# Attention, post-norm and LoRA FFN on 8 cores: where the scaled context is written, and the order of the last Wo and first FFN blocks

## What was changed

1. The scaled context is written in bf16 over the broadcast 1/l (`rb`) and stored from there, not from `cf`. ScalarE's copy of the next context has no wait for that store any more; the load of the next 1/l has. RS goes from 5 to 4 and NM from 11 to 9.
2. The last two Wo blocks are done for token tiles 0 to 3 first, then for 4 to 7. The norm and transposes of tiles 0 to 3 move into Wo tiles 54 to 57, those of tiles 4 to 7 into the first four FFN tiles.
3. The FFN takes its column blocks in the order 6, 7, 0, 1, 2, 3, 4, 5, so it begins with the resident ones. The last 16 tiles are blocks 4 and 5; their pieces stay in the ring until they are put out (`r4`) and are not spilled.
4. A fifth weight slot `wx` takes half block 30; half block 31 goes to slot 2.

```diff
@@ constants
+OFF_WX = 180224
+OSEQ = (6, 7, 0, 1, 2, 3, 4, 5)
+NSP2 = 4
-RS = 5
-NM = 11
+RS = 4
+NM = 9
@@ tiles and ring
+def wo_tile(q):
+    if q < 48:
+        return q // 8, q % 8
+    n = q - 48
+    return 6 + n // 4 % 2, n % 4 + n // 8 * 4
+
 def ffn_tile(q):
     if q < 48:
-        return q // 8, q % 8
-    return 6 + (q - 48) % 2, (q - 48) // 2
+        return OSEQ[q // 8], q % 8
+    return OSEQ[6 + (q - 48) % 2], (q - 48) // 2
...
-    seq += [("rr", q % 8, q // 8) for q in range(48)]
-    seq += [("r2", tt, ob) for tt in range(NTT) for ob in range(NSPILL)]
+    seq += [("rr", q % 8, q // 8) for q in range(32)]
+    for tt in range(NTT):
+        seq += [("r4", tt, 4), ("r4", tt, 5)] + [("r2", tt, ob) for ob in range(NSP2)]
@@ prog_gpsimd
-            for hb in range(4, 32):
+            for hb in range(4, 30):
                 if hb % 2 == 0:
                     g.wait_ge(SM["pe_ha"], (hb - 4) // 2 + 1)
+                elif hb == 17:
+                    g.wait_ge(SM["pe_m"], 60)
                 else:
                     g.wait_ge(SM["pe_m"], 8 * ((hb - 4) // 2 + 1))
                 g.dma_start(out=wb[hb % 4]..., in_=d_wb[hb]).then_inc(SM["wb%d" % (hb % 4)], 16)
+                if hb == 27:
+                    g.wait_ge(SM["pe_t"], 64)
+                    g.wait_ge(SM["pe_h"], 2)
+                    g.dma_start(out=wx..., in_=d_wb[30]).then_inc(SM["wxd"], 16)
+            g.wait_ge(SM["pe_ha"], 14)
+            g.dma_start(out=wb[2]..., in_=d_wb[31]).then_inc(SM["wb2"], 16)
@@ prog_sync
                 if J >= 1:
                     sy.wait_ge(SM["dv_cx"], J)
+                    sy.wait_ge(SM["cxo"], 16 * min(J, 24))
                 sy.dma_start(out=rb, in_=d_linv[J:J + 1, :].broadcast_to([128, TOK])).then_inc(SM["rbd"], 16)
                 if J < 24:
                     sy.wait_ge(SM["dv_cx"], J + 1)
-                    sy.dma_start(out=d_cx[J], in_=cfb).then_inc(SM["cxo"], 16)
+                    sy.dma_start(out=d_cx[J], in_=rbb).then_inc(SM["cxo"], 16)
@@ prog_tensor
-                if q < 58:
-                    wo_part(q, 0, 32)
-                else:
+                if 54 <= q < 58:
                     for g in range(8):
                         wo_part(q, 4 * g, 4 * g + 4)
-                        transposes(q - 58, g)
-                if q == 62:
+                        transposes(q - 54, g)
+                else:
+                    wo_part(q, 0, 32)
+                if q == 58:
                     lora_in(0)
...
-                    if q < 2 and kc % 4 == 3:
-                        transposes(6 + q, kc // 4)
+                    if q < 4 and kc % 4 == 3:
+                        transposes(4 + q, kc // 4)
+                    if q == 4 and kc == 11:
+                        lora_in(1)
@@ prog_scalar, context(J)
                 if J >= 1:
                     sc.wait_ge(SM["dv_cx"], J)
-                    if J - 1 < 24:
-                        sc.wait_ge(SM["cxo"], 16 * J)
                 sc.copy(cf, pc).then_inc(SM["ac_cf"], 1)
@@ prog_vector, normalize(J)
                 if J < 24:
-                    v.tensor_tensor(cfb, cf, rb, ALU.mult).then_inc(SM["dv_cx"], 1)
+                    v.tensor_tensor(rbb, cf, rb, ALU.mult).then_inc(SM["dv_cx"], 1)
```

More of the change, by code:

```diff
@@ L153, in acc_count, with ffn_pos @@
     return 16 * J + (i + 1 if i < 8 else 8 + 2 * (i - 7))
+def wo_tile(q):
[3 more added lines that the diff above has]
+    return 6 + n // 4 % 2, n % 4 + n // 8 * 4
 def ffn_tile(q):
     if q < 48:
-        return q // 8, q % 8
-    return 6 + (q - 48) % 2, (q - 48) // 2
+        return OSEQ[q // 8], q % 8
+    return OSEQ[6 + (q - 48) % 2], (q - 48) // 2
+def ffn_pos(q):
+    return q // 8 if q < 48 else 6 + (q - 48) % 2
 def rl_sequence():
@@ L205, in build_nc @@
     d_r1 = nc.dram_tensor("r1sc", [NSPILL, NTT, 128, OBW], F32, kind="Internal").ap()
-    d_r2 = nc.dram_tensor("r2sc", [NSPILL, NTT, 128, OBW], F32, kind="Internal").ap()
+    d_r2 = nc.dram_tensor("r2sc", [NSP2, NTT, 128, OBW], F32, kind="Internal").ap()
     arena = nc.alloc_sbuf_tensor("arena", [128, ARENA_BYTES], U8).ap()
@@ L223, in build_nc @@
     cf = vf32(OFF_CF, TOK)
-    cfb = vbf(OFF_CF, TOK)
+    rbb = vbf(OFF_RB, TOK)
     rb = vf32(OFF_RB, TOK)
@@ L233, in build_nc @@
     wb = [vbf(o, 16 * OBW) for o in OFF_WB]
+    wx = vbf(OFF_WX, 16 * OBW)
     lat = vbf(OFF_LAT, DC * 128)
@@ L290, in build_nc @@
             "cst", "lwd", "wq0", "wq1", "wqx4", "wqx5", "wqx6", "wk0", "wk1", "wvd", "xt0", "xt1",
-            "wb0", "wb1", "wb2", "wb3", "latd",
+            "wb0", "wb1", "wb2", "wb3", "wxd", "latd",
             "pe_qa", "qa_act", "qa_dve", "pe_f", "ev_f", "pe_s", "ac_x", "dv_mk", "dv_acc", "pe_pv",
@@ L359, in prog_gpsimd @@
                 g.dma_start(out=wb[hb % 4].rearrange("p (c w) -> p c w", c=16), in_=d_wb[hb]).then_inc(SM["wb%d" % (hb % 4)], 16)
+                if hb == 27:
+                    g.wait_ge(SM["pe_t"], 64)
+                    g.wait_ge(SM["pe_h"], 2)
+                    g.dma_start(out=wx.rearrange("p (c w) -> p c w", c=16), in_=d_wb[30]).then_inc(SM["wxd"], 16)
+            g.wait_ge(SM["pe_ha"], 14)
+            g.dma_start(out=wb[2].rearrange("p (c w) -> p c w", c=16), in_=d_wb[31]).then_inc(SM["wb2"], 16)
         def prog_sync(sy):
@@ L405, in prog_sync @@
                     sy.dma_start(out=res(ob, tt), in_=d_xr[tt][:, ob * OBW:(ob + 1) * OBW]).then_inc(SM["res%d" % ob], 16)
-            load_bias(sy, 8)
-            load_lora(sy, 0)
             for x in range(48, len(RLSEQ)):
                 kind, tt, ob = RLSEQ[x]
[L410 to L413, removed]
+                if kind == "ln" and tt == 5 and ob == 0:
+                    load_bias(sy, 8)
+                    load_lora(sy, 0)
+                if kind == "rr" and tt == 0:
+                    if ob == 0:
+                        load_bias(sy, 9)
+                        load_lora(sy, 1)
+                    load_bias(sy, 10 + ob)
+                    load_lora(sy, 2 + ob)
+                if kind == "r4" and tt == 0 and ob == 4:
                     load_bias(sy, 14)
                     load_lora(sy, 6)
+                if kind == "r2" and tt == 0 and ob == 0:
                     load_lora(sy, 7)
@@ L424, in load_bias, with load_lora @@
             if n >= 2:
-                sy.wait_ge(SM["dv_a"], 8 * (n - 1))
+                sy.wait_ge(SM["dv_a"], 60 if n == 8 else 8 * (n - 1))
             sy.dma_start(out=bias[n % 2], in_=d_bias[n:n + 1, :].broadcast_to([128, OBW])).then_inc(SM["bi%d" % (n % 2)], 16)
-        def load_lora(sy, ob):
-            if ob >= 1:
-                sy.wait_ge(SM["dv_lb"], ob)
+        def load_lora(sy, n):
+            if n >= 1:
+                sy.wait_ge(SM["dv_lb"], n)
+            ob = OSEQ[n]
             sy.dma_start(out=lbf, in_=d_lbt[:, ob * OBW:(ob + 1) * OBW]).then_inc(SM["lbd"], 16)
@@ L443, in load_piece @@
                     if was in ("xr", "rr"):
-                        q = RLSEQ[x - NRL][2] * 8 + RLSEQ[x - NRL][1] + (64 if was == "rr" else 0)
+                        q = RLSEQ[x - NRL][2] * 8 + RLSEQ[x - NRL][1] + (80 if was == "rr" else 0)
                         sy.wait_ge(SM["dv_c"], q + 1)
@@ L623, in wo_part @@
             def wo_part(q, j0, j1):
-                tt = q % 8
+                ob, tt = wo_tile(q)
                 for j in range(j0, j1):
                     if j in (0, 16):
-                        hb = 2 * (q // 8) + j // 16
+                        hb = 2 * ob + j // 16
                         t.wait_ge(SM["wb%d" % (hb % 4)], 16 * (hb // 4 + 1))
@@ L677, in prog_tensor @@
                 t.wait_ge(SM["dv_b"], q - 4)
-                if q < 58:
-                    wo_part(q, 0, 32)
-                else:
+                if 54 <= q < 58:
                     for g in range(8):
                         wo_part(q, 4 * g, 4 * g + 4)
-                        transposes(q - 58, g)
-                if q == 62:
+                        transposes(q - 54, g)
+                else:
+                    wo_part(q, 0, 32)
+                if q == 58:
                     lora_in(0)
             for q in range(64):
-                ob, tt = ffn_tile(q)
+                tt = ffn_tile(q)[1]
+                p = ffn_pos(q)
                 t.wait_ge(SM["dv_b"], 64 + q - 4)
@@ L694, in prog_tensor @@
                 for kc in range(DC):
[L695 to L698, removed]
+                    hb = 16 + 2 * p + kc // 16
+                    if hb == 30:
+                        w = wx
+                        if kc % 16 == 0:
+                            t.wait_ge(SM["wxd"], 16)
+                    elif hb == 31:
+                        w = wb[2]
+                        if kc % 16 == 0:
+                            t.wait_ge(SM["wb2"], 16 * 8)
+                    else:
+                        w = wb[hb % 4]
+                        if kc % 16 == 0:
+                            t.wait_ge(SM["wb%d" % (hb % 4)], 16 * (hb // 4 + 1))
```

(90 more changed lines are left out.)

## The program it belongs to

```python
def attn(x):
    q = (x @ Wq) per head; k, v = (x @ Wkv) per group, each shared by 4 heads
    scores = q @ k.T, -inf above the diagonal
    weights = softmax(scores / 128 ** 0.5)
    return concat_heads(weights @ v) @ Wo + bo

def ffn(x):
    h = einsum('bsd,nrd->nbsr', x, lora_A)
    return x @ W.T + bias + einsum('nbsr,nor->bso', h, lora_B * (2 * lora_weights))

x = layernorm(x + attn(x))
x = layernorm(x + ffn(x))
```

## The kernel as it stood

| | |
|---|---|
| time, median of 3 | 2377.11 us (2375.99 to 2446.89) |
| the profiled execution's own time | 2372.66 us |
| its span on the slowest core | 2371.1 us |
| spans of the eight cores | 2341.5 to 2371.1 us |
| mean granted TensorE clock, by core | 0.961 to 0.969 |
| TensorE (matmul) busy | 2150.1 us, 91% |
| VectorE busy | 861.2 us, 36% |
| ScalarE busy | 473.2 us, 20% |
| chain that ended last, shares of the span | PE 69%, DMA 22%, DVE 3%, ACT 3%, issue 3% |
| of it, the store of the context (DMA cxsc<-arena) | 10% |

### One profiled run, no edit

One profiled execution on the slowest core, in us unless ns is written; L12 is line 12 of the kernel. 1 busy time (PEld: TensorE's weight loads), 2 busy tenths in 40 slices (PEclk: granted clock), 3 DMA queues, 4 the chain that ended last, 5 costly groups with the idle time before them and its releaser, 6 DMA issues.

```text
span 2371.1 us, 35204 instructions; the slowest of 8 cores (2341.5 to 2371.1 us)
## 1 busy us (share of the span) xinstructions
PE 2150.1 (91%) x12672; PEld 1209.8 (51%) x12672; DVE 861.2 (36%) x1757; ACT 473.2 (20%) x720; POOL 62.6 (3%) x122
## 2 busy tenths in 40 slices
PE   6898965899999989999889969999998999999798
PEld 2377754565666656666544434444444544444343
DVE  0000343333334333434356634222225443333255
ACT  0000333233333333333345520000002400000000
POOL 2000000000000000000000000000000000000000
PEclk9999987899999999999999989999999999999999
DMA  9987644545455454536145287776768657676678
GB/s 153 171 150 131 116 89 85 112 89 112 89 99 103 94 108 81 119 75 121 43 87 151 66 164 169 163 166 156 164 128 208 156 147 161 156 159 159 128 244 256
DMA packets 89880, 315.99 MB, mean 133 GB/s; under 512 B 14448, under 2 KB 14704, under 8 KB 76528
## 3 DMA queue, kind: packets, MB, share of 16 engines
q0 software_dynamic: 16992, 181.46, 44.5%
q1 hardware_dynamic: 49680, 90.33, 12.4%
q10 hardware_dynamic: 23040, 41.95, 5.1%
HBM read 446.79 MB, written 48.37 MB: 209 GB/s over the span
## 4 chain that ended last, share of the span: by engine, by line
PE 69%; DMA 22%; DVE 3%; ACT 3%; issue 3%; POOL 0%; another core or an unknown queue 0%; DVEq 0%; ACTq 0%; SPq 0%; POOLq 0%
PE pf L490 11%; PE ps L698 11%; PE ps L634 10%; DMA cxsc<-arena 10%; PE pf L515 8%; PE pf L698 8%; PE pf L634 7%; DMA arena<-xs 3%; DMA arena<-linv 3%; PE pf L504 3%; PE pc L596 2%; DMA arena<-wqa 2%; DMA linv<-arena 2%; PE ps L559 2%; PE pc L595 1%
## 5 line engine op out<-in xcount | busy, mean ns | idle before, releaser
L490 PE MATMUL pf<-arena 128*128 128x512 bf16 x1792 | 420.3, 380 | 2.5 <-ACT arena L716 2.5
L698 PE MATMUL ps<-arena 128*128 128x512 bf16 x1216 | 273.0, 382 | 16.5 <-DMA arena<-wb 16.5
L760 ACT ACTIVATE arena<-ps 128x1024 bf16<-128x1024 f32 (+7 forms) x256 | 214.8, 839 | 342.5 <-PE ps L559 337.3
L842 DVE TENSOR_TENSOR arena<-arena 128x64 bf16<-128x64 bf16 x256 | 49.0, 191 | 636.3 <-ACT arena L760 636.1
L490 PEld LDWEIGHTS pf<-arena 128*128 128x128 bf16 x1792 | 174.4, 98 | 192.3 <-issue 5.2
L634 PE MATMUL ps<-arena 128*128 128x512 bf16 x1216 | 270.9, 380 | 0.0
L515 PE MATMUL pf<-arena 128*128 128x256 bf16 x2048 | 260.7, 287 | 1.7
L504 PE MATMUL pf<-arena 128*128 128x256 bf16 x2048 | 248.0, 278 | 12.3 <-DMA arena<-xs 12.3
L515 PEld LDWEIGHTS pf<-arena 128*128 128x128 bf16 x2048 | 209.2, 103 | 46.7 <-issue 8.7
L504 PEld LDWEIGHTS pf<-arena 128*128 128x128 bf16 x2048 | 202.8, 100 | 58.4 <-issue 14.7
L862 DVE TENSOR_TENSOR arena<-arena 128x960 f32<-128x960 f32 (+6 forms) x224 | 214.6, 958 | 1.4 <-DVE arena L842 1.0
(11 more groups left out here) (80 smaller groups left out, 1580.0 us busy)
## 6 DMA issues: line engine op xcount, KB each, us to landing
arena<-xs POOLq DMA_DIRECT2D x32, 2048.0 KB, 16.9
arena<-wb POOLq DMA_DIRECT2D x32, 2048.0 KB, 23.6
arena<-wqb POOLq DMA_DIRECT2D x28, 1024.0 KB, 9.4
arena<-r1sc SPq DMA_DIRECT2D x96, 256.0 KB, 4.2
arena<-linv SPq DMA_DIRECT2D x32, 512.0 KB, 9.3
arena<-xr SPq DMA_DIRECT2D x64, 256.0 KB, 4.5
out<-arena ACTq DMA_DIRECT2D x64, 256.0 KB, 4.4
r1sc<-arena ACTq DMA_DIRECT2D x48, 256.0 KB, 4.7
```

Of the source, the lines that this page charges most:

```text
L490: mm = t.matmul(bank, w[:, kc * 128:(kc + 1) * 128], xm[:, kc * TOK + hf * 512:kc * TOK + (hf + 1) * 512], start=(kc == 0), stop=(kc == DC ...
L698: mm = t.matmul(bank, ctx[:, kc * TOK + tt * 128:kc * TOK + (tt + 1) * 128], wb[hb % 4][:, (kc % 16) * OBW:(kc % 16 + 1) * OBW], start=(kc ...
L760: sc.activation(e[:, lo:1024], slot[:, lo:1024], AF.Exp, bias=ebias, scale=EXP_SCALE).then_inc(SM["ac_x"], 1)
L842: v.tensor_tensor(e[:, lo:lo + 64], e[:, lo:lo + 64], mask, ALU.min).then_inc(SM["dv_mk"], 1)
```

## Timing with the edit

The edit saved 5.5% of the run time.

| | before | after |
|---|---|---|
| median time of 4 executions | 2391.14 us (2375.99 to 2446.89) | 2259.25 us (2245.62 to 2483.42) |
| the profiled execution's own time | 2372.66 us | 2245.62 us |
| spans of the eight cores in it | 2341.5 to 2371.1 us | 2232.4 to 2244.1 us |
| mean granted TensorE clock, by core | 0.961 to 0.969 | 0.978 to 0.984 |
| TensorE busy, slowest core | 2150.1 us, 91% | 2100.7 us, 94% |

The ratio after to before is 0.9449, with a 95% interval of 0.9323 to 0.9576: faster by 4 to 7%. In some executions the cores of one die run at a lower clock; the ratios leave those out, the medians in the tables do not. The median before is that of the three executions known to the prediction and a fourth of 2405.17 us.

The account below looks back on a forecast made before the run. TensorE sets the pace, stopped once per attention head while the context store holds back ScalarE's next copy. 2377 us less 95 (idle time), 28 (slow matmuls), 12 (weight loads) and 3 (transposes) gave 2239 us, range 2205 to 2280.

Parts of the forecast that it names:

- The main cause: Attention heads: ScalarE's next context copy waits for an 8.87 us store from the same buffer; TensorE loses 119.7 us in 31 waits.
- The terms for the heads: Attention heads: two savings, 95 us of TensorE's idle time and some 28 us of its slow matmuls.
- Idle time saved: Attention heads: TensorE no longer waits for ScalarE's copy behind the context store; 95 us saved.
- Slow matmuls: Matmuls just after each stall, about 1.7 us slower per head, 41 us over 24 stored heads; some 28 us saved.
- the 25 us left over: First five and last eight heads: the 9.3 us load of 1/l must fit five steps; some 25 us idle remains.
- The weight loads: Second half: the fifth slot removes one of two late weight loads, the other starts as late as before; 12 us saved.
- off the path: Second half: spills left out do not lie on the path that sets the time; no saving counted.
- The transposes: Second half: transposes wait 11.3 us; those of the second half of the tokens again meet weight loads; 3 us saved.
- The rival: Heads: store (8.8) and 1/l load (9.3) chained through one buffer fill each head; about 2360 us; within 2%: 0.05.

## Review

### Why the prediction was right, and where it was wrong

**The total.** It said 2239 us, between 2205 and 2280 us. The median was 2259.25 us and the profiled execution 2245.62 us. The ratio of 0.9449 is 131 us off 2377 us, where 138 us were forecast. The way and the size were right, the total by some luck: the forecast took 123 us off the heads and 15 us off the second half. By stages the heads gave 121.6 us, the second half took 7.3 us more, and the first stage, which the change does not touch, happened to be 7.3 us shorter in the profiled execution.

**The main cause, right.** It said that TensorE lost its time because ScalarE could copy a head's context only after the previous head's scaled context had been stored from the same buffer, 8.9 us. This wait was the main cause of the gain, and all of the gain that can be told from noise is in the heads: with the product written over the broadcast 1/l and the earlier steps, and nothing else of the change, the kernel took 2246.37 us against 2369.88 us, and the two stretches of heads 0 to 23 fell by 127.7 us on one core. The rest of the change without these two took 2375.04 us, no difference (ratio 0.9993).

**The terms for the heads, right in sum.** Idle time saved: 95 us said, 95.2 us measured in heads 0 to 23. Slow matmuls: 28 us said, 32.5 us measured. That the first fits to 0.2 us is chance: the 25 us left over were put on the first five and the last eight heads, but the first five kept only 8.4 us, and the last eight, whose contexts are not stored and which so had little to gain, kept 34.1 of 35.1 us. The second term was taken from how long matmuls took after one stall, 1.7 us too long, for every head. The trace agrees with the sense of it: the granted clock of the long heads was 0.96 while TensorE stood still about 2.6 us in each, and 1.00 once it no longer did. But not every stall was followed by the lower clock. The clock records show 14 stretches at 1.2 GHz in these 18 heads, 54.6 us together, and none after 4 of the 18 stalls; at half speed that is a loss of 27.3 us, and TensorE's busy time fell by 26.3 us. The Trainium skill, "TensorE: Matmul & The Clock Gate", "HAM oscillation — how this bites in real kernels", describes the pattern, a kernel that waits for a DMA once per tile and starts each tile cold, at the lower clock. The trace agrees for 14 of 18 heads, not for every one; in the whole span one core had 186.6 us at 1.2 GHz before and 102.2 us after.

**What the prediction took as one cause is two.** It spoke of the store's 8.9 us as given, and of the earlier steps as a detail. With the steps moved alone and the old buffer kept the kernel took 2256.38 us, and with the new buffer and the old steps 2248.8 us. Either removes the stall in the long heads. The store was slow where it was issued right behind a large load: in the kernel before 175 of 192 stores, over all cores, went out at most 1.5 us behind one and took a median of 9.2 us, the other 17 took 2.0 us; with the product two steps earlier the same store landed in 3.4 us on the slowest core. Whether the two steps or the faster store did more there is open: two steps are 6.8 us and the store landed 5.4 us sooner, and either is more than the 4.7 us that ScalarE waited per long head (47.4 us in 10 waits). The Trainium skill, "DMA: Bandwidth & Descriptors", "Issuing engines are not separate DMA queues", says that DMAs started by scalar, sync or gpsimd run on the same 16 engines and interleave; the traces agree: 8.8 to 9.9 us with the product in step 11, 2.1 to 4.6 us with it in step 9 (medians of each run's slowest core).

**The weight loads, right alone and lost in company.** The prediction said that a fifth weight slot takes away one of two late weight loads and saves 12 us. Added alone to the new heads it took 15 us off the last stage, from FFN tile 40 to the end (194.1 to 179.1 us). In the whole change the last stage is 192.1 us. The step that failed is that leaving out spills (stores of row pieces to DRAM that come back later) was put at nothing, as "off the path": what was left out is off it, but the pieces of blocks 4 and 5 now live in the ring of eight until they are put out, so the load for a token tile waits until the outputs of the tile two before it are stored. The chain of waits of the kernel after shows it as a loop of stores and loads (start us, us):

```profile
2122.58 3.30 DMA out<-arena
...
2127.43 5.26 DMA arena<-r1sc
...
2140.20 3.55 DMA out<-arena
...
2145.29 5.54 DMA arena<-r1sc
```

One turn takes 17.9 us (2145.29 less 2127.43) for two matmul tiles that TensorE does in 14.2 us. TensorE's tiles rotate through five PSUM banks, and its only wait in this stage is one of 2.5 us for weights, so the lag stays hidden until it has finished; then VectorE drains for 26.5 us where it took 11.3 us. With eight more places for these pieces the drain was 10.9 us and the last stage 183.3 us; the kernel's time did not fall with it (2247.7 and 2253.4 us), because the slowest core lost some 11 us in stages ahead of it, which these places do not touch; why it did is open.

**The transposes, wrong in sign.** The prediction said that doing the tokens by halves saves 3 us on the transposes. The last 16 Wo tiles and the first 8 FFN tiles took 7.6 us more (209.0 to 216.6 us), and 6.5 us more with the old heads. Without the new orders of Wo and FFN blocks the stage took 208.7 us, even with the fifth slot, so the new orders are what costs; no run takes the two apart. By the trace the row pieces of the second half of the tokens are loaded behind and between two 2 MB weight loads. Issues on the weight queue, and the matmuls that waited:

```profile
1721.91 0.53 POOL L380 DMA_DIRECT2D arena<-wb  x1 [23.64 <-PE ps L669]
1725.36 0.61 POOL L380 DMA_DIRECT2D arena<-wb  x1 [2.92 <-PE ps L669]
```

```profile
1743.51 0.59 PE L685 MATMUL pc<-arena 128*128 128x128 bf16 x4 [5.19 <-DVE arena L1022]
1743.89 1.91 PE L744 MATMUL pf<-arena 128*128 128x512 bf16 x4
1753.14 0.59 PE L685 MATMUL pc<-arena 128*128 128x128 bf16 x4 [7.34 <-DVE arena L1022]
1753.52 1.91 PE L744 MATMUL pf<-arena 128*128 128x512 bf16 x4
```

The eight pieces issued from 1722.8 to 1731.3 us took 19.7 to 29.7 us to arrive, the seven issued from 1753.0 to 1759.6 us, with no weight load before them for 27 us, took 2.9 to 5.7 us; TensorE stood for 5.19 and 7.34 us. After each stall four matmuls take 1.91 us where four take 1.03 us elsewhere. The prediction had seen that these pieces fall together with weight loads, and mis-sized what it costs. That the weight loads make the pieces late is read from these times and was not tested by a run of its own.

**The rival, rightly given little, but there in one head.** It said that store and load of 1/l through one buffer could fill each head, with VectorE standing in the product and the masks late. In the long heads TensorE's idle time is 0.05 us of 644.3. The first three periods fell from 36 to 40 us to 23.5 us each, the load of 1/l included. In the last head VectorE did stand in the product for 15.77 us until 1/l had landed, and TensorE for 17.58 us behind it. The new buffer has no part in this, since the last eight contexts are not stored from it; what was late was the store of 1/l itself, 17.2 us for 4 KB behind three 2 MB weight loads. That store took 15.8 us before as well, and Wo then waited 13.9 us for the product, so little was lost. The earlier product lets the masks wait too: with the new buffer the last eight heads took 205.8 us with it and 200.6 us without.

### What to carry to other kernels

When a buffer is read by a store and then overwritten by the engine that frees the bottleneck's accumulator, the store's whole latency is in the loop. Write the result over the operand that is needed last, or move the product so that the store starts before a large load does; one of the two was enough here, and it pays to look at which big transfer is issued at the same moment. Moving the product forward also moves VectorE's wait for its operand in front of the masks: look at what can make that operand late. Before keeping pieces in a ring to save a spill, count how many turns the ring has to look ahead: here it saved 8 MB of traffic and no time.

### What was not expected of the hardware

A store of 256 KB took 2.1 to 4.6 us (medians of each run's slowest core) in the kernels that issue it ahead of the 1 MB weight load (by 4.5 us in the head shown), and 8.8 to 9.9 us in those that issue it 0.3 to 1.2 us behind that load. Inside the kernel before the same store took 8.0 to 17.5 us at most 1.5 us behind a large load and 2.0 us (median) farther from one. The load of 1/l by broadcast took 9.3 us before and 5.8 us after on the slowest core; by core the medians were 6.3 to 9.3 us before, 8.0 to 9.7 us with the new buffer alone, and 3.6 to 5.9 us with the steps moved, so this gain too came with the steps. Removing stalls of only 2.6 us in heads of 40 us brought back a further 1.5 us in each on average (26.3 us of busy time over 18 heads), because 14 of the 18 stalls had been followed by a stretch at 1.2 GHz.
